# A serial mixer between two matmul passes: the decay branch on its own semaphore, interleaved with the convolution's taps

## The chip, the cores and the metric

One core of one Trainium2 chip. The metric is the device time of one execution in microseconds, as the median of several runs.

## The reference

A two-layer graph network. Layer 0 ends in a slice-attention block whose 64 slice tokens go through a small state-space mixer; that mixer is where the change acts.

```python
def _hydra(u, in_w, conv_w, conv_b, dt_bias, A_log, Dp, fcD_w, norm_w, out_w):
    zxbcdt = u @ in_w.T                       # u: 64 tokens x 512
    z, xBC, dt = split(zxbcdt)                # 512, 512 + 2*64, 2*8
    dt = softplus(dt + dt_bias)               # two directions
    xBC = silu(causal_conv3(xBC) + conv_b)
    dA = exp(dt * -exp(A_log))
    # scan over 64 tokens, forward and backward: h = h*dA + dt*B*x ; y = C.h
    ...
    y = y_fw_shifted + y_bw_shifted + x_og * repeat(x_og @ fcD_w.T + Dp, P)
    yg = y * silu(z)
    yg = yg * rsqrt(mean(yg**2) + 1e-5) * norm_w
    return yg @ out_w.T
...
x = x + gnn0(layernorm(x), adj)               # adj @ ..., pass 1
x = x + slice_attention(layernorm(x))         # holds _hydra
x = x + gnn1(layernorm(x), x2, adj, adj, ...) # adj @ ..., pass 2
x = x + moe(layernorm(x))
```

## The kernel before

The 4096 x 4096 adjacency matrix is streamed twice in units of 128 x 1024, each split on the chip into a rounded part (ScalarE) and a rest (VectorE, every fourth one GpSimd) for three matmuls per product. Between the two passes stands the mixer, on one core and with data for 64 tokens only: its steps go back and forth between TensorE, VectorE and ScalarE, and one semaphore, "mixer", counts all of them in one order (the list MIXER). A step waits for the count of the step before it in that list. The scan over tokens is done as a matrix: the decays are spread over heads and tokens ("spread"), multiplied by a matrix of ones per direction on TensorE ("keep_ps"), scanned on VectorE ("scan") and multiplied by the product of C and B ("mix"). Behind the mixer, its result msl is multiplied with the kept slice weights ("deslice"), the second pass's first units are loaded, and the second pass follows. ScalarE rounds x2 and GpSimd forms its rest (x2h, x2l) as soon as ScalarE has done its last mixer step.

Of the kernel before, what the change touches and what calls it, by code (L numbers as in the profile page):

```python
# [9 lines left out]
ALU = mybir.AluOpType  # L10
ACT = mybir.ActivationFunctionType
# [42 lines left out]
def build_network(nc, A, out_t, scratch_xn, scratch_w):  # L54
# [7 lines left out]
    with ctx:  # L62
# [84 lines left out]
        def hs(n):  # L147
# [37 lines left out]
                 "exp", "plus", "recip", "silu", "x_ps", "dt_neg", "dt_exp", "dt_plus", "dt_ln", "dt", "dt_a", "dt_a_min",  # L185
                 "keep", "spread", "keep_ps", "scan", "skip", "xdt", "y_ps", "y",
                 "gated_raw", "square", "ms", "ms_ln", "ms_guess", "ms_n1", "ms_n2", "ms_root", "gated", "gated_ps",
                 "ygt", "ot_ps", "ott", "msl_ps", "msl"]

# [3 lines left out]
        def mixer_done(ins):  # L193
            ins.then_inc(sem("mixer"), 1)

# [247 lines left out]
        def _(pe):  # L443
# [127 lines left out]
            pe.wait_ge(sem("mixer_in"), 16 * 13)  # L571
            mixer_after(pe, "norm")
            for hb in range(HB):
                nc.tensor.transpose(ps[:, 2, hb * P:(hb + 1) * P], tn[:, hb, :], ident[:])
            for hb in range(HB):
                last = nc.tensor.matmul(ps[0:1, 3, hb * P:(hb + 1) * P], hrr[:, hb:hb + 1], ident[:], start=True, stop=True)
            mixer_done(last)
            mixer_after(pe, "slices")
            for h in range(HEADS):
                o = HP * (h % 2)  # L580
                dst = ps[o:o + HP, 0, (h // 2) * G:(h // 2 + 1) * G]
                nc.tensor.matmul(dst, wfxt[:, h * HP:(h + 1) * HP], slices_t[:, h * G:(h + 1) * G], start=True, stop=False)
                last = nc.tensor.matmul(dst, bfx[0:1, h * HP:(h + 1) * HP], rrow[0:1, h * G:(h + 1) * G],
                                        start=False, stop=True)
            mixer_done(last)
            mixer_after(pe, "st")
            for m in range(6):
                w, c = (P, DI + m * P) if m < 4 else (64, 2 * DI + (m - 4) * 64)
                for kb in range(4):
                    nc.tensor.matmul(ps[0:w, 2, m * 64:(m + 1) * 64], hin[:, kb, c:c + w], st_t[:, kb, 0:64],  # L590
                                     start=(kb == 0), stop=(kb == 3))
            for kb in range(4):
                last = nc.tensor.matmul(ps[:, 3, 0:16], st_t[:, kb, :], hin[:, kb, NIN - 16:NIN], start=(kb == 0), stop=(kb == 3))
            mixer_done(last)

            for kb in range(4):
                last = nc.tensor.matmul(ps[0:64, 4, :], st_t[:, kb, 0:64], hin[:, kb, 0:DI], start=(kb == 0), stop=(kb == 3))
            last.then_inc(sem("gate_step"), 1)
            mixer_after(pe, "silu")
            for mb in range(4):  # L600
                nc.tensor.transpose(ps[:, 2, mb * P:(mb + 1) * P], xtd[:, mb, :], ident[:])
            nc.tensor.matmul(ps[:, 7, 0:64], bt[0:64, :], ct[0:64, :], start=True, stop=True)
            for mb in range(4):
                last = nc.tensor.matmul(ps[0:64, 0, 0:HEADS], xtd[:, mb, 0:64], fcdt[:, mb, :], start=(mb == 0), stop=(mb == 3))
            mixer_done(last)
            mixer_after(pe, "spread")
            mixer_done(nc.tensor.matmul(ps[:, 5, :], sameside, decay.rearrange("p h t -> p (h t)"), start=True, stop=True))
            mixer_after(pe, "xdt")
            for h in range(HEADS):
                last = nc.tensor.matmul(ps[0:64, 6, h * HP:(h + 1) * HP], mix[:, h, :], xdt[:, h, :], start=True, stop=True)  # L610
            mixer_done(last)
            mixer_after(pe, "gated")
            for b in range(4):
                last = nc.tensor.transpose(ps[:, 2, b * 64:(b + 1) * 64], yy[0:64, b * P:(b + 1) * P], ident[0:64, 0:64])
            mixer_done(last)
            mixer_after(pe, "ygt")
            for ob in range(4):
                for b in range(4):
                    last = nc.tensor.matmul(ps[:, 7, ob * 64:(ob + 1) * 64], hout[:, b, ob * P:(ob + 1) * P], ygt[:, b, :],
                                            start=(b == 0), stop=(b == 3))  # L620
            mixer_done(last)
            mixer_after(pe, "ott")
            for h in range(HEADS):
                o = HP * (h % 2)
                last = nc.tensor.matmul(ps[o:o + G, 3, (h // 2) * D:(h // 2 + 1) * D], ott[o:o + HP, h // 2, :],
                                        outwt[o:o + HP, h // 2, :], start=True, stop=True)
            mixer_done(last)
# [185 lines left out]
        def _(act):  # L813
# [110 lines left out]
            act.wait_ge(sem("alog_step"), 1)  # L924
            nc.scalar.activation(hea, hvec[:, 1, :], ACT.Exp).then_inc(sem("alog_step"), 1)
            mixer_after(act, "tap2")
            nc.scalar.activation(xe[:, 0:4, :], xc[:, 0:4, :], ACT.Exp, scale=-1.0)
            mixer_done(nc.scalar.activation(xe[0:64, 4:6, :], xc[0:64, 4:6, :], ACT.Exp, scale=-1.0))
            act.wait_ge(sem("gate_step"), 1)
            nc.scalar.activation(ze[0:64, :], ps[0:64, 4, :], ACT.Exp, scale=-1.0).then_inc(sem("gate_step"), 1)  # L930
            mixer_after(act, "dt_neg")
            mixer_done(nc.scalar.activation(dtn, dtn, ACT.Exp, scale=-1.0))
            mixer_after(act, "dt_plus")
            mixer_done(nc.scalar.activation(dtl, dtn, ACT.Ln))
            mixer_after(act, "dt_a_min")
            mixer_done(nc.scalar.activation(dta, dta, ACT.Exp, scale=-1.0))
            mixer_after(act, "gated_raw")
            mixer_done(nc.scalar.activation(ze[0:64, :], yy[0:64, :], ACT.Square, accum_out=hss[0:64, :]))
            mixer_after(act, "ms")
            mixer_done(nc.scalar.activation(hln[0:64, :], hms[0:64, :], ACT.Ln))  # L940
            mixer_after(act, "ms_ln")
            mixer_done(nc.scalar.activation(hr0[0:64, :], hln[0:64, :], ACT.Exp, scale=-0.5))
# [133 lines left out]
        def _(dve):  # L1076
# [166 lines left out]
            dve.wait_ge(sem("sums_ok"), NB)  # L1243
            dve.wait_ge(sem("unit_used"), NU * NB)
            mixer_done(nc.vector.tensor_scalar(hden, sums[:, :, D], EPS, None, ALU.add))
            mixer_after(dve, "den")
            mixer_done(nc.vector.reciprocal(hrden, hden))
            mixer_after(dve, "rden")
            for hb in range(HB):
                nc.vector.tensor_scalar(tn[:, hb, :], sums[:, hb, 0:D], hrden[:, hb:hb + 1], None, ALU.mult)  # L1250
            mixer_done(nc.vector.tensor_tensor(hrr, sums[:, :, D], hrden, ALU.mult))
            dve.wait_ge(sem("mixer_in"), 16 * 13)

            nc.vector.tensor_scalar(hvec[:, 1, :], hvec[:, 1, :], 88.0, None, ALU.min).then_inc(sem("alog_step"), 1)
            mixer_after(dve, "slices_ps")
            nc.vector.tensor_copy(slices_t[:], ps[:, 2, :])
            mixer_done(nc.vector.tensor_copy(rrow[0:1, :], ps[0:1, 3, :]))
            mixer_after(dve, "st_ps")
            mixer_done(nc.vector.tensor_copy(st_t[:].rearrange("p b (r g) -> p b r g", r=2),
                                             ps[:, 0, 0:256].rearrange("p (b g) -> p b g", b=4).unsqueeze(2)  # L1260
                                             .to_broadcast([P, 4, 2, G])))
            mixer_after(dve, "in_ps")
            nc.vector.memset(xp[:, :, 0:2], 0.0)
            nc.vector.tensor_copy(xp[:, 0:4, 2:66], ps[:, 2, 0:256].rearrange("p (b g) -> p b g", b=4))
            nc.vector.tensor_copy(xp[0:64, 4:6, 2:66], ps[0:64, 2, 256:384].rearrange("p (b g) -> p b g", b=2))
            nc.vector.tensor_tensor(dtu[0:64, :], ps[0:64, 3, 0:8], hvec[0:64, 0, :], ALU.add)
            mixer_done(nc.vector.tensor_tensor(dtu[64:P, :], ps[64:P, 3, 8:16], hvec[64:P, 0, :], ALU.add))

            for tap, before_step in ((2, "pad"), (1, "tap0"), (0, "tap1")):
                mixer_after(dve, before_step)  # L1270
# [76 lines left out]
            for b in range(4):  # L1347
                last = nc.vector.tensor_scalar(ygt[:, b, :], ps[:, 2, b * 64:(b + 1) * 64], normw[:, b:b + 1], None, ALU.mult)
# [454 lines left out]
```

## Time and profile before

| | before |
|---|---|
| median of 3 runs | 1257.17 us (1255.12 to 1259.05) |
| profiled execution, its own time | 1257.33 us |
| span of its trace | 1255.6 us |
| granted TensorE clock, mean | 0.919 |
| busy share PE / DVE / ACT / POOL | 86% / 64% / 49% / 38% |

Busy time of the engines around the mixer, by stretches of the trace (microseconds from the start of the span; columns as the head line says, with the number of instructions in brackets, the granted TensorE clock as a share of full speed, and the share of the DMA engines):

```profile
core 0: us, PE busy (x) PEld busy (x) DVE busy (x) ACT busy (x) POOL busy (x), PEclk, DMA share, GB/s
487.00:497.00 10.00, 6.85 (x49) 5.92 (x47) 2.90 (x12) 2.00 (x4) 0.21 (x1) 0.84 0.08 25
497.00:516.00 19.00, 17.66 (x89) 15.33 (x90) 1.47 (x4) 0.00 (x0) 0.00 (x0) 0.50 0.00 1
516.00:541.00 25.00, 11.22 (x40) 5.09 (x38) 18.80 (x47) 1.83 (x6) 0.00 (x0) 0.64 0.00 0
541.00:557.00 16.00, 9.80 (x53) 8.97 (x52) 4.45 (x14) 4.64 (x5) 8.86 (x1) 0.50 0.00 1
557.00:566.00 9.00, 8.94 (x16) 3.66 (x16) 2.71 (x4) 2.12 (x2) 0.00 (x0) 0.79 0.64 235
```

### The profile page before, as it was taken

The numbers are of one execution on the slowest core, as the hardware profiler recorded it, in microseconds if no ns is written. First come the engines' busy times: TensorE is split into PE (matmuls) and PEld (weight loads), VectorE is DVE, ScalarE is ACT, GpSimd is POOL, SyncE is SP. The second block draws the span as 40 slices with busy tenths as digits, with TensorE's granted clock in tenths as the row PEclk, the third lists the DMA queues.
The fourth block names the chain that finished last, engine by engine and source line by source line (L and its number), as shares of the span: only waits on it lengthen the run. The fifth ranks groups of instructions, "written<-read, shape, count | busy, mean of one in ns | idle before, by whom it ended". The sixth has DMA issues, their size and how long they took to land.

```text
span 1255.6 us, 16703 instructions
## 1 busy us (share of the span) xinstructions
PE 1079.4 (86%) x4803; PEld 833.8 (66%) x4803; DVE 809.5 (64%) x1906; ACT 618.1 (49%) x1134; POOL 480.4 (38%) x435
## 2 busy tenths in 40 slices
PE   5999879897889876668999999999999961999982
PEld 4777657576667664444878787777878741888761
DVE  4999857877777664538546474564746533777764
ACT  3888755555555541025444444444444420777760
POOL 1777736645674552022001312213032122355561
PEclk9999889999989896659999999999999995999995
DMA  7930186665766635010665655646466412576645
GB/s 252 424 135 0 57 280 214 210 205 188 224 210 200 193 126 174 1 67 17 234 218 153 216 184 199 232 155 218 153 219 224 141 51 86 214 249 234 233 157 211
DMA packets 65950, 224.78 MB, mean 179 GB/s; under 512 B 12177, under 2 KB 13873, under 8 KB 59634
## 3 DMA queue, kind: packets, MB, share of 16 engines
q1 hardware_dynamic: 60338, 211.82, 50.0%
q0 software_dynamic: 4992, 10.36, 2.3%
q10 hardware_dynamic: 576, 2.10, 0.4%
q8 instruction: 17, 0.28, 0.1%
q14 instruction: 27, 0.22, 0.1%
HBM read 185.80 MB, written 38.45 MB: 179 GB/s over the span
## 4 chain that ended last, share of the span: by engine, by line
PE 51%; issue 16%; DVE 14%; POOL 11%; DMA 3%; ACT 3%; SPq 0%; DVEq 0%; POOLq 0%; ACTq 0%
PE ps L258 13%; PE ps L260 13%; PE ps L259 13%; POOL scratch_y L1740 3%; DVE t_al L247 3%; POOL t_al L247 2%; DVE t_acc L1159 2%; POOL t_lg L1645 2%; PE ps L668 2%; PE ps L669 2%; PE ps L546 1%; DMA t_raw<-in_adjt 1%; POOL t_lg L1650 1%; ACT t_ah L239 1%; DVE t_acc L1156 1%
## 5 line engine op out<-in xcount | busy, mean ns | idle before, releaser
L247 DVE TENSOR_TENSOR t_al<-t_raw,t_ah 128x1024 fp32r<-128x1024 f32 x224 | 296.0, 1328 | 226.8 <-ACT t_ah L239 226.5
L239 ACT ACTIVATE t_ah<-t_raw 128x1024 fp32r<-128x1024 f32 x256 | 267.9, 1055 | 241.3 <-PE ps L260 198.0
L1714 POOL DMA_INDIRECT scratch_slots<-t_xs,t_sli x64 | 67.5, 1055 | 171.2 <-DVE t_sli L1487 154.2
L258 PE MATMUL ps<-t_ah,t_x0h 128*128 128x512 f32 x256 | 123.1, 481 | 8.8 <-DVE t_al L247 5.5
L247 POOL TENSOR_TENSOR t_al<-t_raw,t_ah 128x1024 fp32r<-128x1024 f32 x32 | 86.3, 2697 | 111.9 <-ACT t_ah L239 111.9
L1740 POOL DMA_INDIRECT scratch_y<-t_yo,t_idx x92 | 88.8, 965 | 83.2 <-ACT t_yo L1047 61.6
L258 PE MATMUL ps<-t_ah,t_x2h 128*128 128x512 f32 x256 | 115.0, 449 | 3.2 <-issue 3.2
L259 PE MATMUL ps<-t_al,t_x0h 128*128 128x512 f32 x256 | 106.3, 415 | 0.0
L260 PE MATMUL ps<-t_ah,t_x0l 128*128 128x512 f32 x256 | 106.0, 414 | 0.0
L260 PE MATMUL ps<-t_ah,t_x2l 128*128 128x512 f32 x256 | 100.6, 393 | 0.0
L258 PE MATMUL ps<-t_ah,t_xnh 128*128 128x512 f32 x256 | 100.5, 392 | 0.0
L260 PE MATMUL ps<-t_ah,t_xnl 128*128 128x512 f32 x256 | 100.2, 391 | 0.0
L259 PE MATMUL ps<-t_al,t_x2h 128*128 128x512 f32 x256 | 100.2, 391 | 0.0
L259 PE MATMUL ps<-t_al,t_xnh 128*128 128x512 f32 x256 | 99.7, 390 | 0.0
L857 ACT ACTIVATE t_prod<-ps,t_node 128x128 f32<-128x128 f32 x256 | 69.8, 387 | 12.6 <-PE ps L260 10.7
L1030 ACT ACTIVATE t_gel<-ps,t_wbuf 128x512 f32<-128x512 f32 x92 | 63.3, 688 | 24.0 <-PE ps L260 23.7
L258 PEld LDWEIGHTS ps<-t_ah,t_x0h 128*128 128x128 f32 x256 | 52.3, 204 | 26.5 <-issue 17.1
L258 PE MATMUL ps<-t_w2h,t_hth 128*128 128x512 f32 (+1 forms) x160 | 61.7, 385 | 8.2 <-DVE t_acc L1159 6.0
L1645 POOL TENSOR_TENSOR t_lg<-t_lg,t_smx 128x512 f32<-128x512 f32 x32 | 52.8, 1658 | 41.4 <-DVE t_smx L1209 41.4
L1580 DVE TENSOR_TENSOR t_gelo<-t_gel,t_geh 128x512 fp32r<-128x512 f32 x92 | 63.7, 692 | 3.2
L259 PEld LDWEIGHTS ps<-t_al,t_x0h 128*128 128x128 f32 x256 | 52.3, 204 | 15.2 <-issue 6.7
L260 PE MATMUL ps<-t_w2h,t_htl 128*128 128x512 f32 (+1 forms) x160 | 60.7, 381 | 0.0
(329 smaller groups left out, 2314.5 us busy)
## 6 DMA issues: line engine op xcount, KB each, us to landing
t_raw<-in_adjt SPq DMA_DIRECT2D x256, 512.0 KB, 4.1
t_wbuf<-scratch_weights SPq DMA_DIRECT2D x23, 1028.0 KB, 5.1
scratch_slots<-t_zi SPq DMA_DIRECT2D x16, 1056.0 KB, 25.3
scratch_weights<-t_wst SPq DMA_DIRECT2D x8, 1028.0 KB, 5.9
t_xr<-scratch_slots SPq DMA_DIRECT2D x23, 264.0 KB, 4.9
t_hin<-in_hin SPq DMA_DIRECT2D x1, 2336.0 KB
t_res<-in_xt SPq DMA_DIRECT2D x1, 2048.0 KB, 17.7
t_m1raw<-in_m SPq DMA_DIRECT2D x8, 256.0 KB, 6.0
```

Source lines behind the costliest of these rows:

```text
L239: nc.scalar.activation(ah[:, s, :], raw[:, s, :], ACT.Copy).then_inc(sem("rounded"), 1)
L247: which.tensor_tensor(al[:, s, :], raw[:, s, :], ah[:, s, :].bitcast(F32), ALU.subtract).then_inc(lo_sem(u), 1)
L258: nc.tensor.matmul(o, wh, mh, start=start, stop=False)
L259: nc.tensor.matmul(o, wh, ml, start=False, stop=False)
L260: return nc.tensor.matmul(o, wl, mh, start=False, stop=stop)
L668: nc.tensor.matmul(ps[:, 4, :], mlp[:, layer, :], g1[:], start=True, stop=True).then_inc(sem("mlp_ps"), 1)
L857: last = nc.scalar.activation(prod[:, q % 2, i, :], ps[:, 5 + i // 4, (i % 4) * D:(i % 4 + 1) * D], ACT.Copy, scale=node[:, par, q, k:k + 1])
L1030: nc.scalar.activation(gel[:, k % 4, :], ps[:, k % 4, :], ACT.Gelu, bias=wbuf[:, i % NX, c:c + 1])\
L1580: nc.vector.tensor_tensor(gelo[:, k % 4, :], gel[:, k % 4, :], geh[:, k % 4, :].bitcast(F32), ALU.subtract)\
L1645: nc.gpsimd.tensor_tensor(hg(lg[:, q, :]), hg(lg[:, q, :]), smx[:, q, :].unsqueeze(2).to_broadcast([P, HEADS, G]), ALU.subtract).then_inc( ...
L1714: nc.gpsimd.indirect_dma_start(out=xg, out_offset=bass.IndirectOffsetOnAxis(ap=sli[:, c, q:q + 1].bitcast(U32), axis=0), in_=xs[:, c, q, : ...
L1740: nc.gpsimd.indirect_dma_start(out=ybuf, out_offset=bass.IndirectOffsetOnAxis(ap=idx[:, i, r:r + 1].bitcast(U32), axis=0), in_=yo[:, i % 2 ...
```

## The change

The steps of the decay branch (dt, its softplus, the decay and its exponential, "spread", "keep_ps", "scan") leave the list MIXER and get a list and a semaphore of their own, KEEP and "keep". The mixer's code of each engine is put in a function of a slot t, called for t from 16 to 47 in order; this only orders the instructions of each engine. The matmul of the decays writes PSUM bank 6 in place of bank 5. TensorE's and VectorE's waits for the mixer's loads stand a step later.

```diff
-  MIXER = [..., "tap0", "tap1", "tap2", "exp", "plus", "recip", "silu", "x_ps", "dt_neg", "dt_exp", "dt_plus", "dt_ln",
-           "dt", "dt_a", "dt_a_min", "keep", "spread", "keep_ps", "scan", "skip", "xdt", ...]
+  MIXER = [..., "tap0", "tap1", "tap2", "exp", "plus", "recip", "silu", "x_ps", "mix", "xdt", ...]
+  KEEP = ["dt_neg", "dt_exp", "dt_plus", "dt_ln", "dt", "dt_a", "dt_a_min", "keep", "spread", "keep_ps", "scan"]
 # TensorE, in order
   transposes of tn ("slices_ps")           - behind the wait for the loads   + ahead of it
   ... st_ps, in_ps, z
+  keep_after(pe, "spread")
+  keep_done(nc.tensor.matmul(ps[:, 6, :], sameside, decay, start=True, stop=True))
   mixer_after(pe, "silu")
   ... transposes of xtd, B x C, fcdt       ("x_ps")
-  mixer_after(pe, "spread")
-  mixer_done(nc.tensor.matmul(ps[:, 5, :], sameside, decay, start=True, stop=True))
   mixer_after(pe, "xdt")
 # ScalarE, in order
-  xe = exp(-xc) ("exp");  ze = exp(-z);  dtn = exp(-dtn);  dtl = ln(dtn);  dta = exp(-dta)
+  dtn = exp(-dtn);  dtl = ln(dtn);  ze = exp(-z);  dta = exp(-dta);  xe = exp(-xc) ("exp")
 # VectorE, in order
-  hvec clamp ahead of the slice copies
+  hvec clamp behind the slice copies
   in_ps -> xp, dtu
-  tap 2; tap 1; tap 0
-  xe + 1; 1 / xe; xtd, bt, ct ("silu")
-  gate of z: ze + 1; 1 / ze; z * zs
-  dt_neg; dt_plus; dt; dt_a; dt_a_min
-  mix = 0; decay = perm0 * dta ("spread")
-  scan
+  dt_neg; tap 2
+  dt_plus; tap 1
+  dt; dt_a; dt_a_min; tap 0
+  mix = 0; decay = perm0 * dta ("spread"); xe + 1
+  1 / xe; xtd, bt, ct ("silu")
+  scan
+  gate of z: ze + 1; 1 / ze; z * zs
   mix; fcs; xdt; xo
   y; gated; norm; ygt; ott; msl
```

## Rows read from the trace of the kernel before

**Rows 1.** Timeline, VectorE: start us, busy us, engine, line, operation, tiles [idle before, releaser]

```profile
521.30 0.29 DVE L1281 TENSOR_SCALAR t_hsc<-t_hsc 128x256 f32<-128x256 f32 x1 [0.68 <-ACT t_hsc L928]
...
530.29 0.17 DVE L1302 TENSOR_SCALAR t_hsc<-t_hsc 128x8 f32<-128x8 f32 x1 [0.27 <-ACT t_hsc L932]
530.73 0.17 DVE L1304 SCALAR_TENSOR_TENSOR t_hsc<-t_hsc 128x8 f32<-128x8 f32 x1 [0.28 <-ACT t_hsc L934]
...
531.72 0.48 DVE L1312 MEMSET t_hsc<- 128x512 f32 x1 [0.41 <-ACT t_hsc L936]
...
534.91 1.22 DVE L1317 TENSOR_TENSOR_SCAN t_hsc<-ps,t_hcst 128x512 f32<-128x512 f32 x1 [2.17 <-PE ps L607]
```

**Rows 2.** Timeline of ScalarE, z's exponential and the second pass's first split

```profile
521.33 0.59 ACT L930 ACTIVATE t_hin<-ps 64x512 f32<-64x512 f32 x1
...
562.18 1.06 ACT L239 ACTIVATE t_ah<-t_raw 128x1024 fp32r<-128x1024 f32 x1 [14.77 <-issue]
```

**Rows 3.** Timeline of TensorE, first matmuls of the output stage

```profile
557.03 8.94 PE L636 MATMUL ps<-t_sw_t,t_pre 128*128 128x512 f32 x16 [0.79 <-DVE t_pre L1353]
```

More of the change, by code:

```diff
@@ L194, in mixer_done, with keep_after, keep_done @@
             ins.then_inc(sem("mixer"), 1)
+        def keep_after(eng, step):
+            eng.wait_ge(sem("keep"), KEEP.index(step) + 1)
+        def keep_done(ins):
+            ins.then_inc(sem("keep"), 1)
         def pairs(b):
@@ L568, in _ @@
                 post1(slot, NB - 1)
[L571 to L604, printed above, removed]
@@ L605, in _ @@
-            mixer_done(last)
-            mixer_after(pe, "spread")
[L607 to L626, printed above, removed]
@@ L627, in _, with mixer_pe @@
-            mixer_done(last)
+            def mixer_pe(t):
+                if t == 18:
+                    mixer_after(pe, "norm")
+                    for hb in range(HB):
+                        nc.tensor.transpose(ps[:, 2, hb * P:(hb + 1) * P], tn[:, hb, :], ident[:])
+                    for hb in range(HB):
+                        last = nc.tensor.matmul(ps[0:1, 3, hb * P:(hb + 1) * P], hrr[:, hb:hb + 1], ident[:], start=True, stop=True)
+                    mixer_done(last)
+                if t == 20:
+                    pe.wait_ge(sem("mixer_in"), 16 * 13)
+                    mixer_after(pe, "slices")
+                    for h in range(HEADS):
+                        o = HP * (h % 2)
+                        dst = ps[o:o + HP, 0, (h // 2) * G:(h // 2 + 1) * G]
+                        nc.tensor.matmul(dst, wfxt[:, h * HP:(h + 1) * HP], slices_t[:, h * G:(h + 1) * G], start=True, stop=False)
+                        last = nc.tensor.matmul(dst, bfx[0:1, h * HP:(h + 1) * HP], rrow[0:1, h * G:(h + 1) * G],
+                                                start=False, stop=True)
+                    mixer_done(last)
+                if t == 21:
+                    mixer_after(pe, "st")
+                    for m in range(6):
+                        w, c = (P, DI + m * P) if m < 4 else (64, 2 * DI + (m - 4) * 64)
+                        for kb in range(4):
+                            nc.tensor.matmul(ps[0:w, 2, m * 64:(m + 1) * 64], hin[:, kb, c:c + w], st_t[:, kb, 0:64],
+                                             start=(kb == 0), stop=(kb == 3))
+                    for kb in range(4):
+                        last = nc.tensor.matmul(ps[:, 3, 0:16], st_t[:, kb, :], hin[:, kb, NIN - 16:NIN], start=(kb == 0), stop=(kb == 3))
+                    mixer_done(last)
+                    for kb in range(4):
+                        last = nc.tensor.matmul(ps[0:64, 4, :], st_t[:, kb, 0:64], hin[:, kb, 0:DI], start=(kb == 0), stop=(kb == 3))
+                    last.then_inc(sem("gate_step"), 1)
+                if t == 27:
+                    keep_after(pe, "spread")
+                    keep_done(nc.tensor.matmul(ps[:, 6, :], sameside, decay.rearrange("p h t -> p (h t)"), start=True, stop=True))
+                if t == 32:
+                    mixer_after(pe, "silu")
+                    for mb in range(4):
+                        nc.tensor.transpose(ps[:, 2, mb * P:(mb + 1) * P], xtd[:, mb, :], ident[:])
+                    nc.tensor.matmul(ps[:, 7, 0:64], bt[0:64, :], ct[0:64, :], start=True, stop=True)
+                    for mb in range(4):
+                        last = nc.tensor.matmul(ps[0:64, 0, 0:HEADS], xtd[:, mb, 0:64], fcdt[:, mb, :], start=(mb == 0), stop=(mb == 3))
+                    mixer_done(last)
+                if t == 35:
+                    mixer_after(pe, "xdt")
+                    for h in range(HEADS):
+                        last = nc.tensor.matmul(ps[0:64, 6, h * HP:(h + 1) * HP], mix[:, h, :], xdt[:, h, :], start=True, stop=True)
+                    mixer_done(last)
+                if t == 40:
+                    mixer_after(pe, "gated")
+                    for b in range(4):
+                        last = nc.tensor.transpose(ps[:, 2, b * 64:(b + 1) * 64], yy[0:64, b * P:(b + 1) * P], ident[0:64, 0:64])
+                    mixer_done(last)
+                if t == 42:
+                    mixer_after(pe, "ygt")
+                    for ob in range(4):
+                        for b in range(4):
+                            last = nc.tensor.matmul(ps[:, 7, ob * 64:(ob + 1) * 64], hout[:, b, ob * P:(ob + 1) * P], ygt[:, b, :],
+                                                    start=(b == 0), stop=(b == 3))
+                    mixer_done(last)
+                if t == 44:
+                    mixer_after(pe, "ott")
+                    for h in range(HEADS):
+                        o = HP * (h % 2)
+                        last = nc.tensor.matmul(ps[o:o + G, 3, (h // 2) * D:(h // 2 + 1) * D], ott[o:o + HP, h // 2, :],
+                                                outwt[o:o + HP, h // 2, :], start=True, stop=True)
+                    mixer_done(last)
@@ L628, in _ @@
+            for t in range(NU, 3 * NU):
+                mixer_pe(t)
             mixer_after(pe, "msl")
@@ L921, in _ @@
                 post1(slot, NB - 1)
[L924 to L939, printed above, removed]
@@ L940, in _, with mixer_act @@
-            mixer_done(nc.scalar.activation(hln[0:64, :], hms[0:64, :], ACT.Ln))
-            mixer_after(act, "ms_ln")
-            mixer_done(nc.scalar.activation(hr0[0:64, :], hln[0:64, :], ACT.Exp, scale=-0.5))
+            def mixer_act(t):
+                if t == 19:
+                    act.wait_ge(sem("alog_step"), 1)
+                    nc.scalar.activation(hea, hvec[:, 1, :], ACT.Exp).then_inc(sem("alog_step"), 1)
+                if t == 23:
+                    keep_after(act, "dt_neg")
+                    keep_done(nc.scalar.activation(dtn, dtn, ACT.Exp, scale=-1.0))
+                if t == 24:
+                    keep_after(act, "dt_plus")
+                    keep_done(nc.scalar.activation(dtl, dtn, ACT.Ln))
+                    act.wait_ge(sem("gate_step"), 1)
+                    nc.scalar.activation(ze[0:64, :], ps[0:64, 4, :], ACT.Exp, scale=-1.0).then_inc(sem("gate_step"), 1)
+                if t == 25:
+                    keep_after(act, "dt_a_min")
+                    keep_done(nc.scalar.activation(dta, dta, ACT.Exp, scale=-1.0))
+                    mixer_after(act, "tap2")
+                    nc.scalar.activation(xe[:, 0:4, :], xc[:, 0:4, :], ACT.Exp, scale=-1.0)
+                    mixer_done(nc.scalar.activation(xe[0:64, 4:6, :], xc[0:64, 4:6, :], ACT.Exp, scale=-1.0))
+                if t == 36:
+                    mixer_after(act, "gated_raw")
+                    mixer_done(nc.scalar.activation(ze[0:64, :], yy[0:64, :], ACT.Square, accum_out=hss[0:64, :]))
+                if t == 37:
+                    mixer_after(act, "ms")
+                    mixer_done(nc.scalar.activation(hln[0:64, :], hms[0:64, :], ACT.Ln))
+                    mixer_after(act, "ms_ln")
+                    mixer_done(nc.scalar.activation(hr0[0:64, :], hln[0:64, :], ACT.Exp, scale=-0.5))
@@ L944, in _ @@
+            for t in range(NU, 3 * NU):
+                mixer_act(t)
             act.wait_ge(sem("sums_ok"), NB)
@@ L1240, in _, with tap @@
                 post1(slot, NB - 1)
[L1243 to L1269, printed above, removed]
+            def tap(k, before_step):
                 mixer_after(dve, before_step)
@@ L1272, in _ @@
                     w = P if m < 4 else 64
-                    src, o = xp[0:w, m, tap:tap + 64], xc[0:w, m, :]
-                    if tap == 2:
+                    src, o = xp[0:w, m, k:k + 64], xc[0:w, m, :]
+                    if k == 2:
                         last = nc.vector.tensor_scalar(o, src, convw[0:w, m, 2:3], convw[0:w, m, 3:4], ALU.mult, ALU.add)
                     else:
-                        last = nc.vector.scalar_tensor_tensor(o, src, convw[0:w, m, tap:tap + 1], o, ALU.mult, ALU.add)
+                        last = nc.vector.scalar_tensor_tensor(o, src, convw[0:w, m, k:k + 1], o, ALU.mult, ALU.add)
@@ L1278, in _ @@
                 mixer_done(last)
-            mixer_after(dve, "exp")
-            nc.vector.tensor_scalar(xe[:, 0:4, :], xe[:, 0:4, :], 1.0, None, ALU.add)
-            mixer_done(nc.vector.tensor_scalar(xe[0:64, 4:6, :], xe[0:64, 4:6, :], 1.0, None, ALU.add))
-            mixer_after(dve, "plus")
-            nc.vector.reciprocal(xe[:, 0:4, :], xe[:, 0:4, :])
-            mixer_done(nc.vector.reciprocal(xe[0:64, 4:6, :], xe[0:64, 4:6, :]))
-            mixer_after(dve, "recip")
-            for r in range(2):
-                nc.vector.tensor_tensor(xtd[:, :, r * 64:(r + 1) * 64], xc[:, 0:4, :], xe[:, 0:4, :], ALU.mult)
-                nc.vector.tensor_tensor(bt[0:64, r * 64:(r + 1) * 64], xc[0:64, 4, :], xe[0:64, 4, :], ALU.mult)
@@ L1309, in _ @@
-            mixer_after(dve, "dt_a")
-            mixer_done(nc.vector.tensor_scalar(dta, dta, 200.0, None, ALU.min))
-            mixer_after(dve, "keep")
-            nc.vector.memset(mix, 0.0)
-            mixer_done(nc.vector.tensor_tensor(decay, perm0.unsqueeze(1).to_broadcast([P, HEADS, 64]),
-                                               dta.unsqueeze(2).to_broadcast([P, HEADS, 64]), ALU.mult))
-            mixer_after(dve, "keep_ps")
-            mixer_done(nc.vector.tensor_tensor_scan(scan.rearrange("p h t -> p (h t)"), ps[:, 5, :], rperm, 0.0,
-                                                    ALU.mult, ALU.add))
@@ L1341, in _ @@
-            mixer_done(nc.vector.tensor_tensor(hr2[0:64, :], hr1[0:64, :], hms[0:64, :], ALU.mult))
-            mixer_after(dve, "ms_n2")
-            mixer_done(nc.vector.scalar_tensor_tensor(hrs[0:64, :], hr2[0:64, :], 1.5, hr0[0:64, :], ALU.add, ALU.mult))
-            mixer_after(dve, "ms_root")
-            mixer_done(nc.vector.tensor_scalar(yy[0:64, :], yy[0:64, :], hrs[0:64, :], None, ALU.mult))
-            mixer_after(dve, "gated_ps")
-            for b in range(4):
-                last = nc.vector.tensor_scalar(ygt[:, b, :], ps[:, 2, b * 64:(b + 1) * 64], normw[:, b:b + 1], None, ALU.mult)
@@ L1349, in _, with mixer_dve @@
-            mixer_done(last)
-            mixer_after(dve, "ot_ps")
-            mixer_done(nc.vector.tensor_copy(ott.rearrange("p b t -> p (b t)"), ps[:, 7, 0:256]))
-            mixer_after(dve, "msl_ps")
-            mixer_done(nc.vector.tensor_copy(msl[:], ps[:, 3, :]))
+            def mixer_dve(t):
+                if t == 16:
+                    dve.wait_ge(sem("sums_ok"), NB)
+                    dve.wait_ge(sem("unit_used"), NU * NB)
+                    mixer_done(nc.vector.tensor_scalar(hden, sums[:, :, D], EPS, None, ALU.add))
+                    mixer_after(dve, "den")
+                    mixer_done(nc.vector.reciprocal(hrden, hden))
+                    mixer_after(dve, "rden")
+                    for hb in range(HB):
+                        nc.vector.tensor_scalar(tn[:, hb, :], sums[:, hb, 0:D], hrden[:, hb:hb + 1], None, ALU.mult)
+                    mixer_done(nc.vector.tensor_tensor(hrr, sums[:, :, D], hrden, ALU.mult))
+                if t == 18:
+                    mixer_after(dve, "slices_ps")
+                    nc.vector.tensor_copy(slices_t[:], ps[:, 2, :])
+                    mixer_done(nc.vector.tensor_copy(rrow[0:1, :], ps[0:1, 3, :]))
+                    dve.wait_ge(sem("mixer_in"), 16 * 13)
+                    nc.vector.tensor_scalar(hvec[:, 1, :], hvec[:, 1, :], 88.0, None, ALU.min).then_inc(sem("alog_step"), 1)
+                if t == 20:
+                    mixer_after(dve, "st_ps")
+                    mixer_done(nc.vector.tensor_copy(st_t[:].rearrange("p b (r g) -> p b r g", r=2),
+                                                     ps[:, 0, 0:256].rearrange("p (b g) -> p b g", b=4).unsqueeze(2)
+                                                     .to_broadcast([P, 4, 2, G])))
+                if t == 22:
+                    mixer_after(dve, "in_ps")
+                    nc.vector.memset(xp[:, :, 0:2], 0.0)
+                    nc.vector.tensor_copy(xp[:, 0:4, 2:66], ps[:, 2, 0:256].rearrange("p (b g) -> p b g", b=4))
+                    nc.vector.tensor_copy(xp[0:64, 4:6, 2:66], ps[0:64, 2, 256:384].rearrange("p (b g) -> p b g", b=2))
+                    nc.vector.tensor_tensor(dtu[0:64, :], ps[0:64, 3, 0:8], hvec[0:64, 0, :], ALU.add)
+                    mixer_done(nc.vector.tensor_tensor(dtu[64:P, :], ps[64:P, 3, 8:16], hvec[64:P, 0, :], ALU.add))
+                    mixer_after(dve, "pad")
+                    keep_done(nc.vector.scalar_tensor_tensor(dtn, dtu, -1.0, dtu, ALU.mult, ALU.max))
+                    tap(2, "pad")
+                if t == 23:
+                    keep_after(dve, "dt_exp")
+                    keep_done(nc.vector.tensor_scalar(dtn, dtn, 1.0, None, ALU.add))
+                    tap(1, "tap0")
+                if t == 24:
+                    keep_after(dve, "dt_ln")
+                    keep_done(nc.vector.scalar_tensor_tensor(dtv, dtu, 0.0, dtl, ALU.max, ALU.add))
+                    keep_after(dve, "dt")
+                    dve.wait_ge(sem("alog_step"), 2)
+                    keep_done(nc.vector.tensor_tensor(dta, hea, dtv, ALU.mult))
+                    keep_after(dve, "dt_a")
+                    keep_done(nc.vector.tensor_scalar(dta, dta, 200.0, None, ALU.min))
+                    tap(0, "tap1")
+                if t == 26:
+                    keep_after(dve, "keep")
+                    nc.vector.memset(mix, 0.0)
+                    keep_done(nc.vector.tensor_tensor(decay, perm0.unsqueeze(1).to_broadcast([P, HEADS, 64]),
+                                                      dta.unsqueeze(2).to_broadcast([P, HEADS, 64]), ALU.mult))
+                    mixer_after(dve, "exp")
+                    nc.vector.tensor_scalar(xe[:, 0:4, :], xe[:, 0:4, :], 1.0, None, ALU.add)
+                    mixer_done(nc.vector.tensor_scalar(xe[0:64, 4:6, :], xe[0:64, 4:6, :], 1.0, None, ALU.add))
+                if t == 27:
+                    mixer_after(dve, "plus")
+                    nc.vector.reciprocal(xe[:, 0:4, :], xe[:, 0:4, :])
+                    mixer_done(nc.vector.reciprocal(xe[0:64, 4:6, :], xe[0:64, 4:6, :]))
+                if t == 29:
+                    mixer_after(dve, "recip")
+                    for r in range(2):
+                        nc.vector.tensor_tensor(xtd[:, :, r * 64:(r + 1) * 64], xc[:, 0:4, :], xe[:, 0:4, :], ALU.mult)
+                        nc.vector.tensor_tensor(bt[0:64, r * 64:(r + 1) * 64], xc[0:64, 4, :], xe[0:64, 4, :], ALU.mult)
+                    mixer_done(nc.vector.tensor_tensor(ct[0:64, :], xc[0:64, 5, :], xe[0:64, 5, :], ALU.mult))
+                    keep_after(dve, "keep_ps")
+                    keep_done(nc.vector.tensor_tensor_scan(scan.rearrange("p h t -> p (h t)"), ps[:, 6, :], rperm, 0.0,
+                                                           ALU.mult, ALU.add))
+                if t == 30:
+                    dve.wait_ge(sem("gate_step"), 2)
+                    nc.vector.tensor_scalar(ze[0:64, :], ze[0:64, :], 1.0, None, ALU.add).then_inc(sem("gate_step"), 1)
+                    dve.wait_ge(sem("gate_step"), 3)
+                    nc.vector.reciprocal(zs[0:64, :], ze[0:64, :]).then_inc(sem("gate_step"), 1)
+                    dve.wait_ge(sem("gate_step"), 4)
+                    nc.vector.tensor_tensor(zs[0:64, :], ps[0:64, 4, :], zs[0:64, :], ALU.mult).then_inc(sem("gate_step"), 1)
+                if t == 33:
+                    mixer_after(dve, "x_ps")
+                    keep_after(dve, "scan")
+                    nc.vector.tensor_tensor(mix[0:64, :, 1:64], scan[0:64, :, 0:63],
+                                            ps[0:64, 7, 0:63].unsqueeze(1).to_broadcast([64, HEADS, 63]), ALU.mult)
+                    nc.vector.tensor_tensor(mix[64:P, :, 0:63], scan[64:P, :, 62::-1],
+                                            ps[64:P, 7, 1:64].unsqueeze(1).to_broadcast([64, HEADS, 63]), ALU.mult)
+                    mixer_done(nc.vector.tensor_tensor(fcs[0:64, :], ps[0:64, 0, 0:8], hvec[0:64, 2, :], ALU.add))
+                    mixer_after(dve, "mix")
+                    nc.vector.tensor_tensor(xdt, heads(ps[:, 2, :]), dtv.unsqueeze(2).to_broadcast([P, HEADS, HP]), ALU.mult)
+                    mixer_done(nc.vector.tensor_tensor(heads(xo[0:64, :]), heads(ps[0:64, 2, :]),
+                                                       fcs[0:64, :].unsqueeze(2).to_broadcast([64, HEADS, HP]), ALU.mult))
+                if t == 35:
+                    mixer_after(dve, "y_ps")
+                    mixer_done(nc.vector.tensor_tensor(yy[0:64, :], ps[0:64, 6, :], xo[0:64, :], ALU.add))
+                    mixer_after(dve, "y")
+                    dve.wait_ge(sem("gate_step"), 5)
+                    mixer_done(nc.vector.tensor_tensor(yy[0:64, :], yy[0:64, :], zs[0:64, :], ALU.mult))
+                if t == 36:
+                    mixer_after(dve, "square")
+                    mixer_done(nc.vector.tensor_scalar(hms[0:64, :], hss[0:64, :], 1.0 / DI, EPS, ALU.mult, ALU.add))
+                if t == 38:
+                    mixer_after(dve, "ms_guess")
+                    mixer_done(nc.vector.scalar_tensor_tensor(hr1[0:64, :], hr0[0:64, :], -0.5, hr0[0:64, :], ALU.mult, ALU.mult))
+                    mixer_after(dve, "ms_n1")
+                    mixer_done(nc.vector.tensor_tensor(hr2[0:64, :], hr1[0:64, :], hms[0:64, :], ALU.mult))
+                    mixer_after(dve, "ms_n2")
+                    mixer_done(nc.vector.scalar_tensor_tensor(hrs[0:64, :], hr2[0:64, :], 1.5, hr0[0:64, :], ALU.add, ALU.mult))
+                    mixer_after(dve, "ms_root")
+                    mixer_done(nc.vector.tensor_scalar(yy[0:64, :], yy[0:64, :], hrs[0:64, :], None, ALU.mult))
+                if t == 40:
+                    mixer_after(dve, "gated_ps")
+                    for b in range(4):
+                        last = nc.vector.tensor_scalar(ygt[:, b, :], ps[:, 2, b * 64:(b + 1) * 64], normw[:, b:b + 1], None, ALU.mult)
+                    mixer_done(last)
+                if t == 42:
+                    mixer_after(dve, "ot_ps")
+                    mixer_done(nc.vector.tensor_copy(ott.rearrange("p b t -> p (b t)"), ps[:, 7, 0:256]))
+                if t == 44:
+                    mixer_after(dve, "msl_ps")
+                    mixer_done(nc.vector.tensor_copy(msl[:], ps[:, 3, :]))
@@ L1354, in _ @@
+            for t in range(NU, 3 * NU):
+                mixer_dve(t)
             dve.wait_ge(sem("small_in"), 16 * 13)
```

39 lines of the change are left out of this document (1 added, 38 removed).

## The prediction

> Where the change acts, no engine is full: the mixer is one serial chain, and it sets the start of everything behind it. The first matmul of the output stage starts 0.79 us after VectorE's last copy of the mixer [rows 3], and the reloads that are released with it let ScalarE go on only at 562.18 us [rows 2]. So what the chain loses comes off the end, if nothing else takes over.
>
> Inside the chain VectorE is the limit between the convolution and the mixed product. Its work there stays the same; what can go are its waits: 0.68 us for the gate exponential of the convolution, 0.27, 0.28 and 0.41 us for ScalarE's three small steps of the step sizes, and 2.17 us for the decay matmul, together 3.81 us [rows 1]. Placed between the taps, ScalarE's steps run under the taps; the decay matmul runs under the reciprocal and products, and the scan no longer waits for it.
>
> One wait comes new. ScalarE now does the gate's exponential of z before the decay exponential, and z's exponential cannot start before 521.33 us and is followed by the next step about 0.6 us later [rows 2]. VectorE's taps ended at 520.62 (521.30 less 0.68 [rows 1]); with five small operations of about 0.17 us between them they end at about 521.5, and the decay exponential at about 522.15. That leaves an idle stretch of some 0.6 us. Net: 3.81 - 0.6 = 3.2 us. The other engine orders (transposes ahead of the load wait, the clamp of the decay rates after the slice copy) move nothing on the chain, since both were ready. The store of x2's rest ends with the same step of the chain as before and moves along.
>
> The strongest way to no gain: TensorE's share of busy time near the output stage changes and its clock stays at the lower level through the first deslicing matmuls, some 3 us more, so that the time stays at about 1257.5 us.
>
> I forecast 1254.0 us, range 1250.8 to 1256.6. The gain is just under 0.3% (3.8 us), so faster by over 0.3% has 0.34, within 0.3% 0.60, slower 0.06.

## The result and the profile after

| | before | after |
|---|---|---|
| median of 9 runs | 1256.85 us (1252.66 to 1259.05) | 1252.96 us (1249.91 to 1253.39) |
| profiled execution, its own time | 1257.33 us | 1253.39 us |
| span of its trace | 1255.6 us | 1251.6 us |

The ratio is 0.9969, 95% interval 0.9955 to 0.9982: 3.9 us faster (2.3 to 5.7), by 0.31%. The interval is wide beside the gain, so the traces have to carry the reading.

These are the rows of VectorE in the changed kernel, from the copy of the projection into xp to the last product ahead of y's matmul. They answer to [rows 1]:

```profile
513.76 0.41 DVE L1308 COPY t_hsc<-ps 128x256 f32<-128x256 f32 x1 [10.92 <-issue]
...
514.44 0.17 DVE L1311 TENSOR_TENSOR t_hsc<-ps,t_hvec 64x8 f32<-64x8 f32 x1
514.64 0.17 DVE L1313 SCALAR_TENSOR_TENSOR t_hsc<-t_hsc 128x8 f32<-128x8 f32 x1
514.73 1.41 DVE L1278 TENSOR_SCALAR t_hsc<-t_hsc,t_convw 128x64 f32<-128x64 f32 x6
516.07 0.15 DVE L1317 TENSOR_SCALAR t_hsc<-t_hsc 128x8 f32<-128x8 f32 x1
516.18 1.25 DVE L1280 SCALAR_TENSOR_TENSOR t_hsc<-t_hsc,t_convw 128x64 f32<-128x64 f32 x6
...
517.83 1.25 DVE L1280 SCALAR_TENSOR_TENSOR t_hsc<-t_hsc,t_convw 128x64 f32<-128x64 f32 x6
519.59 0.48 DVE L1330 MEMSET t_hsc<- 128x512 f32 x1 [0.52 <-ACT t_hsc L957]
519.99 0.63 DVE L1331 TENSOR_TENSOR t_slices_t<-t_hcst,t_hsc 128x512 f32<-128x512 f32 x1
520.54 0.28 DVE L1334 TENSOR_SCALAR t_hsc<-t_hsc 128x256 f32<-128x256 f32 x1
...
524.76 1.22 DVE L1347 TENSOR_TENSOR_SCAN t_hsc<-ps,t_hcst 128x512 f32<-128x512 f32 x1
...
532.49 0.67 DVE L1366 TENSOR_TENSOR t_hin<-ps,t_hsc 64x512 f32<-64x512 f32 x1
```

Of the five waits in [rows 1] none is left; the scan has no bracket at all. One wait is new, 0.52 us before the decay is spread. From the start of the first row to the end of the last it is 533.16 - 513.76 = 19.40 us. Call this the stretch. In the kernel before it took 539.02 - 515.73 = 23.29 us, between these two rows:

```profile
515.73 0.41 DVE L1264 COPY t_hsc<-ps 128x256 f32<-128x256 f32 x1 [10.92 <-issue]
...
538.35 0.67 DVE L1328 TENSOR_TENSOR t_hin<-ps,t_hsc 64x512 f32<-64x512 f32 x1
```

ScalarE of the changed kernel: z's exponential stands ahead of the decay exponential and waits for z's matmuls. The last row is the second pass's first split; it starts 5.57 us earlier than before (it answers to [rows 2]):

```profile
518.73 0.59 ACT L954 ACTIVATE t_hin<-ps 64x512 f32<-64x512 f32 x1 [2.27 <-PE ps L607]
519.23 0.20 ACT L957 ACTIVATE t_hsc<-t_hsc 128x8 f32<-128x8 f32 x1
...
556.61 1.06 ACT L245 ACTIVATE t_ah<-t_raw 128x1024 fp32r<-128x1024 f32 x1 [15.08 <-issue]
```

TensorE of the changed kernel, the first matmuls of the output stage, and what it waits for behind them (the first row answers to [rows 3]):

```profile
551.16 8.56 PE L655 MATMUL ps<-t_sw_t,t_pre 128*128 128x512 f32 x16 [0.79 <-DVE t_pre L1396]
560.86 0.66 PE L664 MATMUL ps<-t_ident,t_g 128*128 128x128 f32 x4 [1.14 <-DVE t_g L1409]
```

TensorE's matmuls of z, the decay matmul and the first matmul of pass 2, before and after:

```profile
515.60 5.69 PE L597 MATMUL ps<-t_hin,t_st_t 128*64 128x512 f32 x8
532.80 2.07 PE L607 MATMUL ps<-t_slices_t,t_hcst 128*128 128x512 f32 x2 [5.30 <-DVE t_slices_t L1313]
595.44 0.77 PE L258 MATMUL ps<-t_ah,t_x2h 128*128 128x512 f32 x1 [3.20 <-issue]
```

```profile
513.63 5.06 PE L607 MATMUL ps<-t_hin,t_st_t 128*64 128x512 f32 x8
520.68 1.12 PE L611 MATMUL ps<-t_slices_t,t_hcst 128*128 128x512 f32 x2 [1.98 <-DVE t_slices_t L1331]
589.86 0.77 PE L264 MATMUL ps<-t_ah,t_x2h 128*128 128x512 f32 x1 [3.20 <-issue]
```

The spans of the two traces differ by 4.0 us. By landmarks: the copy into xp comes 1.97 us earlier, the stretch is 3.89 us shorter, from its end to the first matmul of pass 2 it takes 0.28 us more (56.70 against 56.42), and from there to the end 1.58 us more (661.7 against 660.2). Only the 3.89 us lie where VectorE's and ScalarE's steps were moved. Of the 1.97 us ahead, 1.35 lie in the projection by W_fx, where TensorE's clock differed. TensorE before and after, in three windows around the projection by W_fx (columns: window, us, PE busy (instructions), granted clock, DMA share, GB/s):

```profile
492.00:496.00 4.00, 1.66 (x14) 0.98 0.00 0
496.00:500.00 4.00, 2.63 (x14) 0.50 0.00 0
500.00:504.00 4.00, 4.00 (x21) 0.50 0.00 0
```

```profile
492.00:496.00 4.00, 1.62 (x12) 1.00 0.00 0
496.00:500.00 4.00, 2.96 (x22) 0.93 0.00 0
500.00:504.00 4.00, 3.22 (x16) 0.50 0.00 0
```

From 496 to 500 us the granted clock was 0.93 in the changed kernel's profile, most of it at the upper level (2.4 GHz), and 0.50 in the other, the lower level (1.2 GHz). Whether the change did this is the second question of the experiments.

### The profile page after: what moved, and what is told of

Read it like the earlier page. It is cut to its first block, busy times and chain, and to the rows that moved or that the text cites. A ratio compares the mean times of both kernels' runs of the same rounds, so it can differ in the third digit from the quotient of the medians.

```text
span 1251.6 us, 16704 instructions
## 1 busy us (share of the span) xinstructions
PE 1077.5 (86%) x4803; PEld 832.9 (67%) x4803; DVE 806.0 (64%) x1906; ACT 618.0 (49%) x1134; POOL 482.4 (39%) x435
## 4 chain that ended last, share of the span: by engine, by line
PE 50%; issue 16%; DVE 14%; POOL 11%; DMA 4%; ACT 3%; SPq 1%; DVEq 0%; POOLq 0%; ACTq 0%
PE ps L264 13%; PE ps L266 13%; PE ps L265 13%; POOL scratch_y L1786 3%; DVE t_al L253 3%; POOL t_al L253 2%; DVE t_acc L1188 2%; POOL t_lg L1691 2%; PE ps L687 2%; PE ps L688 2%; DMA t_raw<-in_adjt 2%; ACT t_ah L245 1%; POOL t_lg L1696 1%; PE ps L552 1%; DVE t_acc L1185 1%
```

## The experiments

Theory 1: the gain is VectorE's waits in the stretch, and each microsecond of it goes through to the end. Rival A: part comes from the second semaphore or the earlier transposes by themselves. Rival B: TensorE's clock makes and takes the difference, and the mixer's gain is given back in part or whole. The kernel before was run beside each group of kernels, with medians of 1254.83 and 1254.87 us, 2 us under the 1256.85 us of the result; so times are compared by ratio. The changed kernel was not among them; its ratio is the one of the result.

### Own count, old order

```diff
 # the changed kernel, second semaphore kept
 # VectorE: gate of z; then dt_neg, dt_plus, dt, dt_a, dt_a_min, spread, scan   (none between the taps)
 # TensorE: the decay matmul behind x_ps;  ScalarE: exp(-xc), exp(-z), then the three small steps
```

> The changed kernel with its second semaphore, PSUM bank 6, the transposes ahead of the load wait and the later clamp, but with all decay steps back where they stood before: behind the gate of z, the decay matmul behind x_ps, ScalarE's exponentials in the old order. Theory 1 (the gain is VectorE's waits, and only the placement takes them away): the stretch from VectorE's copy of the projection into xp to the end of xo takes the 23.3 us of before again (19.4 in the changed kernel), and the time is that of the kernel before, 1256.9 us within 1.5. Rival A (part of the gain comes from the separate count or from the transposes issued ahead of the load wait): the time stays near 1254.5 to 1255.5, and the stretch ahead of the copy is 1.5 us shorter than before, as it was in the changed kernel. Rival B (that 1.5 us was the moment at which TensorE's clock fell, by chance): the stretch ahead of the copy lies anywhere between the two, whatever the kernel.

Measured: ratio 1.0014 (1.0000 to 1.0029), median 1256.0 us. The stretch takes 23.37 us, with the five waits of before to a hundredth; the last of them, on VectorE:

```profile
533.86 1.22 DVE L1353 TENSOR_TENSOR_SCAN t_hsc<-ps,t_hcst 128x512 f32<-128x512 f32 x1 [2.17 <-PE ps L619]
```

The semaphore, the bank, the earlier transposes and the later clamp bring nothing alone: rival A falls. The 1.4 us of the projection by W_fx are gone too, although its code is the changed kernel's: from the copy of the slices to the copy of st_t it takes 7.96 us here, 7.89 before, 6.54 after. Over all eight profiles this distance is 6.5 us in four and 7.9 to 8.0 us in four, and both lengths occur with the old and with the new instruction order ahead of it. So this part belongs to the execution, not to the change.

### The gate over the decay matmul, on the single count

```diff
 # the kernel before, VectorE
-  gate of z (ze + 1; 1/ze; z * zs)
   dt_neg; dt_plus; dt; dt_a; dt_a_min; spread
+  gate of z
   scan
```

> The kernel before with one move: VectorE does the gate of z (4.4 us) while TensorE does the decay matmul, in place of ahead of the decay steps. One semaphore, all else as before. Theory 1: the wait of 2.17 us in front of the scan is gone, the three waits for ScalarE's small steps stay (about 0.96 us) and so does that of 0.68 us; the stretch from the copy to the end of xo takes 21.1 us, and the time is about 1254.8 us, a little over half of the gain. Rival B (the end is set by TensorE's clock, and the mixer's waits are given back later): the stretch shortens but the time stays at 1256.9 us within 0.7.

Measured: ratio 1.0006 (0.9992 to 1.0020), and the stretch got longer, 23.90 us. Both expectations missed it. VectorE in this kernel:

```profile
525.22 0.21 DVE L1290 TENSOR_TENSOR t_hsc<-t_hsc 64x64 f32<-64x64 f32 x1
528.21 0.17 DVE L1293 SCALAR_TENSOR_TENSOR t_hsc<-t_hsc 128x8 f32<-128x8 f32 x1 [2.78 <-PE ps L604]
...
535.46 1.21 DVE L1317 TENSOR_TENSOR_SCAN t_hsc<-ps,t_hcst 128x512 f32<-128x512 f32 x1
```

The wait of 2.17 us before the scan went as expected, but 2.78 us appeared before dt_neg: 2.78 - 2.17 = 0.61 us, which is what the stretch gained in length. dt_neg reads dtu, which had been ready for about 12 us. It waits because x_ps stands ahead of it in the one count, and x_ps is TensorE's. The gate had covered this wait.

### The same move, on the own count

```diff
 # own count, old order; VectorE
-  gate of z
   dt_neg; dt_plus; dt; dt_a; dt_a_min; spread
+  gate of z
   scan
```

> The kernel with the old order but the decay steps on their own count (decay steps behind silu, none between the taps), with the gate of z moved between the spreading of the decay and the scan: the same move that on the single count brought a wait of 2.78 us for TensorE's x_ps ahead of the first decay step. Theory 1, refined (the single count ties the first decay step to x_ps, the own count unties it, and only then can work be put over the decay matmul): no wait ahead of the first decay step, none before the scan, and the stretch from the copy into xp to the end of xo takes 23.4 - 2.2 = 21.2 us, where the single count gave 23.9; the time lies about 2.1 us under the kernel before, by 0.17%. Rival (the x_ps matmuls hold VectorE up whatever the count, through their results or TensorE's order): a wait of over 2 us shows elsewhere, at the mixed product or before the scan, and the stretch stays at 23.4 to 23.9 us with the time of before.

Measured: ratio 0.9988 (0.9977 to 0.9998); the stretch takes 21.09 us, 2.28 us less than on the own count in old order and 2.81 us less than the same move on the single count. VectorE: no wait ahead of dt_neg, those for ScalarE left (the three small ones and the 0.68), none before the scan:

```profile
524.12 0.15 DVE L1331 SCALAR_TENSOR_TENSOR t_hsc<-t_hsc 128x8 f32<-128x8 f32 x1
524.55 0.17 DVE L1333 TENSOR_SCALAR t_hsc<-t_hsc 128x8 f32<-128x8 f32 x1 [0.28 <-ACT t_hsc L954]
...
531.35 1.20 DVE L1352 TENSOR_TENSOR_SCAN t_hsc<-ps,t_hcst 128x512 f32<-128x512 f32 x1
```

Neither the count nor this move brings anything alone; together they do.

### The scan at once

```diff
 # the changed kernel, VectorE
   mix = 0; spread
+  scan
   xe + 1; 1 / xe; xtd, bt, ct
-  scan
```

> The changed kernel with the scan moved ahead, right behind the spreading of the decay, so that VectorE waits for the decay matmul again; the taps still cover ScalarE's small steps. Theory 1 (the largest part of the gain is the decay matmul's wait, hidden under the reciprocal and the products): a wait of 1.3 us before the scan if TensorE's clock is at its upper level there, 2.2 us if at the lower; the stretch takes 20.7 to 21.6 us in place of 19.4, and the time is 1.3 to 2.2 us over the changed kernel's, some 0.13% to 0.2% under the kernel before. Rival (the interleaving with the taps is what brings the gain): the stretch stays within 0.3 us of 19.4.

Measured: ratio 0.9977 (0.9963 to 0.9990); the stretch takes 20.48 us, 1.08 more than in the changed kernel. The wait for the decay matmul is back, at TensorE's upper clock level, where it took 1.12 us (2.07 at the lower level in the kernel before):

```profile
522.78 1.12 PE L611 MATMUL ps<-t_slices_t,t_hcst 128*128 128x512 f32 x2 [1.98 <-DVE t_slices_t L1331]
```

```profile
523.95 1.22 DVE L1334 TENSOR_TENSOR_SCAN t_hsc<-ps,t_hcst 128x512 f32<-128x512 f32 x1 [1.22 <-PE ps L611]
```

The stretch came out just under the expected 20.7 to 21.6 us. The wait that has to be hidden thus depends on the clock that the matmul meets: 1.22 us here, 2.17 in the old order. This goes with the placement: in all four kernels with the decay steps between the taps the matmul follows z's matmuls by 0.9 to 2.0 us and took 1.12 or 1.13 us at a granted clock of 1.00; in all four with them behind the convolution's products it took 2.07 or 2.08 us at 0.50.

### z's exponential last

```diff
 # the changed kernel, ScalarE
   dtn = exp(-dtn); dtl = ln(dtn)
-  ze = exp(-z)
   dta = exp(-dta); xe = exp(-xc)
+  ze = exp(-z)
```

> The changed kernel with ScalarE's exponential of z moved behind the decay exponential and the convolution's exponentials. Theory 1: the one wait that the change brought, 0.52 us before the decay is spread, goes; the stretch from the copy to the end of xo takes 18.9 us in place of 19.4, and the time falls by 0.5 us against the changed kernel, to about 1252.4 us. If instead the wait only moves behind the convolution's exponentials, the stretch stays at 19.4 us.

Measured: ratio 0.9965 (0.9946 to 0.9985); the stretch takes 18.95 us, 0.45 us less. The wait of 0.52 us is gone and none came behind it, VectorE again:

```profile
517.73 1.25 DVE L1280 SCALAR_TENSOR_TENSOR t_hsc<-t_hsc,t_convw 128x64 f32<-128x64 f32 x6
519.03 0.48 DVE L1330 MEMSET t_hsc<- 128x512 f32 x1
519.45 0.62 DVE L1331 TENSOR_TENSOR t_slices_t<-t_hcst,t_hsc 128x512 f32<-128x512 f32 x1
519.99 0.27 DVE L1334 TENSOR_SCALAR t_hsc<-t_hsc 128x256 f32<-128x256 f32 x1
```

By time it can't be told from the changed kernel (0.9969, 0.9955 to 0.9982); that the wait was ScalarE's order is shown by the trace. z's matmuls took 5.71 us in this execution, so that with the changed kernel's order the wait would have been longer than 0.52 us.

### Three more reciprocals

```diff
 # the changed kernel, VectorE, in the gate
+  for k in range(3): reciprocal(unused memory k, ze)      # 64 x 512 each
   reciprocal(zs, ze)
```

> The changed kernel with three additional reciprocals of 64 x 512 on VectorE ahead of the gate's own, into memory that nobody reads: a delay of 3 x 3.35 = 10.05 us put on the chain at the gate, and nothing else. Theory 1 (the mixer is one chain, and a microsecond in it is a microsecond at the end): 1253.0 + 10.0 = 1263.0 us, within 1. Rival B (about a third of what the mixer gains or loses is absorbed behind it, as 5.9 us gained at the mixer's end came out as 4.0 at the kernel's end): 1259.5 to 1260.

Measured: ratio 1.0032 (1.0010 to 1.0054). The stretch takes 29.03 us, 9.63 more than in the changed kernel and not 10.05: the gate's own reciprocal starts 9.69 us behind the first of the three, and took 3.29 us in place of 3.35:

```profile
525.70 9.77 DVE L1354 RECIPROCAL t_hin<-t_hin 64x512 f32<-64x512 f32 x3
535.39 3.29 DVE L1355 RECIPROCAL t_hin<-t_hin 64x512 f32<-64x512 f32 x1
```

By ratio the kernel is 0.63% or 7.9 us over the changed one. The interval of this kernel alone is 2.8 us to either side, so 9.6 is inside and the 6.5 to 7 of rival B too: the time doesn't decide between them. The trace is sharper, up to pass 2: from the end of the stretch to the first matmul of pass 2 it took 56.72 us here and 56.70 in the changed kernel. Nothing was absorbed there. From pass 2 to the end it took 2.1 us less than in the changed kernel (659.6 against 661.7). The next table has differences of that size without relation to the stretch, but one profile of each kernel can't exclude that a part is absorbed there.

### All of them together

| kernel | stretch, us | against 23.29 | time against before (ratio times 1254.9 us), us | end of stretch to pass 2, us | pass 2 to the end of the span, us |
|---|---|---|---|---|---|
| three more reciprocals | 29.03 | +5.7 | +4.0 (+1.3 to +6.8) | 56.72 | 659.6 |
| gate over matmul, single count | 23.90 | +0.6 | +0.8 (-1.0 to +2.5) | 56.52 | 658.9 |
| own count, old order | 23.37 | +0.1 | +1.8 (0.0 to +3.6) | 56.41 | 659.3 |
| gate over matmul, own count | 21.09 | -2.2 | -1.5 (-2.9 to -0.3) | 56.19 | 661.9 |
| scan at once | 20.48 | -2.8 | -2.9 (-4.6 to -1.3) | 56.59 | 658.5 |
| the change | 19.40 | -3.9 | -3.9 (-5.6 to -2.3) | 56.70 | 661.7 |
| z's exponential last | 18.95 | -4.3 | -4.4 (-6.8 to -1.9) | 56.22 | 657.5 |

For every kernel the interval of its time holds the change of its stretch. The way from there to pass 2 is the same within 0.5 us, in no order with the gain. Pass 2 to the end varies from 657.5 to 661.9 us without any relation to it (the kernel before: 660.2). This reads as the scatter of single executions: those of the kernel before alone ran from 1250.87 to 1262.96 us.

## Why the prediction was right, and where its sum was off

The main cause of the measured outcome: between the convolution and the mixed product VectorE stood still for 3.81 us in five places, waiting for TensorE's decay matmul (2.17), ScalarE's three small steps of the decay branch (0.96) and the convolution's exponentials (0.68). The new order puts other work of VectorE over all of them and leaves one wait of 0.52 us. The stretch from VectorE's copy of the projection into xp to the end of its last product ahead of y's matmul went from 23.29 to 19.40 us, by 3.89; the kernel's time by 3.9 us (2.3 to 5.7), from 1256.85 to 1252.96 us. The separate semaphore is what lets the order be changed: alone it brought nothing (23.37 us), and without it moving work over the decay matmul brought nothing either (23.90 us).

The forecast was 1254.0 us, made of the 1257.17 us known then less 3.2. That the time agrees to 1 us is partly luck: the kernel before had medians from 1254.83 to 1256.85 us at different times. The gain of 0.31% lies at the 0.3% that the forecast took as a line, with an interval from 0.18% to 0.45% on both sides of it.

- **The mixer is one serial chain and what it loses comes off the end: right up to the second pass, and not contradicted behind it.** Seven kernels with stretches from 18.95 to 29.03 us took 56.2 to 56.7 us from there to the second pass, and their times followed the stretch. GpSimd's forming of x2's rest moved along, from 547.48 to 541.61 us. With 9.63 us put into the stretch by three unneeded reciprocals the time rose by 7.9 us, with an interval that is too wide to tell one for one from a third absorbed.
- **The five waits go: right.** None is in the trace of the changed kernel. With the decay steps put back in the old place on the new semaphore, all five were back and the time was 0.14% (0.00 to 0.29) above the kernel before.
- **The decay matmul's wait, 2.17 us, is the largest part: right.** Hiding it alone, by VectorE's gate of z over it with the decay steps on a semaphore of their own, took 2.28 us off the stretch (23.37 to 21.09). In its new place, right behind z's matmuls, the matmul also meets a granted clock of 1.00 in place of 0.50 and takes 1.12 us in place of 2.07: with the scan put directly behind it the wait was 1.22 us. The decay steps between the taps brought the other 1.69 us (21.09 to 19.40): 0.96 + 0.68 - 0.52 = 1.12 us of waits, and 0.57 us of work that overlaps better.
- **VectorE's work in the stretch stays the same: not quite.** Without the waits it was 19.48 us before and 18.88 us after (23.29 - 3.81 and 19.40 - 0.52), 0.60 us less, as the small steps overlap with neighbours that don't read their result.
- **"Placed between the taps": only half the reason.** The prediction spoke of placement alone. The separate count is what permits it: with the gate of z moved over the decay matmul and all steps still on one semaphore, a wait of 2.78 us appeared before the first decay step, for TensorE's transposes and products of the convolution's result (x_ps), which that step does not read, and the kernel took 1.0006 of the time before.
- **One new wait of about 0.6 us: right,** 0.52 us measured, though its size is partly luck: both its start and its end came about half a microsecond earlier than the prediction had them. It is ScalarE's order: with z's exponential moved last, the wait was gone and the stretch took 18.95 us.
- **Net 3.2 us: too small by 0.7 us; the mis-sized step is when the decay can be spread.** The prediction had the taps end at about 521.5 and the decay exponential at about 522.15. Counted from the copy into xp (515.73 before, 513.76 after) that is 5.8 and 6.4 us; measured were 5.3 us for the taps' end and 5.8 us for the start of spreading. These 0.59 us come off the sum; the rest, 0.12 us, is work behind it that overlapped a little more.
  - What decided was z's exponential. It was taken to start as late as before, 5.6 us behind the copy. It started at 4.97: z's matmuls took 5.06 us, not 5.69, since TensorE's clock rose earlier in them (in their third microsecond the granted clock was 0.56, and 1.00 in the fourth; in the kernel before it was 0.50 in both). This is not the change's doing: the length is 5.7 us in three of the eight profiles and 4.9 to 5.1 in five, with the old and the new order among both. In an execution where they take 5.7 us, z's exponential comes 0.6 us later and the change brings about 3.3 us (3.89 - 0.63, an estimate from these rows; no run shows that pair).
  - The five small operations between the taps were taken at about 0.17 us each, 0.88 in all. They added 0.42 us: the taps ended 5.31 us behind the copy (519.07) against 4.89 before. By itself this did not change the sum, since VectorE waits for ScalarE behind the taps either way; it only makes that wait longer. A small step followed by a step that reads its result started the next 0.18 to 0.20 us later; followed by a tap that does not read it, 0.09 to 0.11 us later, and each tap lets the small step behind it start about 0.07 us before its own end. The Trainium skill, "VectorE: DVE Perf Modes", section "Two Vector instructions with no wait between them", says that a held instruction starts only when every earlier one has finished, and section "The DRAIN you can't avoid" that one that is not held starts earlier. The trace agrees with the latter, with 514.64 + 0.17 running into the tap's start at 514.73.
- **The other engine orders move nothing: right.** The own semaphore, earlier transposes and later clamp with the old order of the decay steps gave the old stretch, 23.37 us. That the projection by W_fx ahead of the stretch ran 1.4 us faster in the changed kernel's profile is TensorE's clock, which fell between 499 and 500 us there and at about 496 us before; the projection took 6.5 us in four and 7.9 to 8.0 in four of eight profiles, both with either order. The Trainium skill, "TensorE: Matmul & The Clock Gate", section "Part 1: The HAM clock gate", says of the clock's rise that its moment is not the same from run to run. These profiles agree for the rise, with z's matmuls at 5.06 or 5.7 us, and show the same of the fall, with the projection at 6.5 or 7.9 us.
- **The way to no gain, a clock that stays low in the output stage: did not happen.** The first 16 matmul records there took 8.56 us at a granted clock of 0.83, and 8.94 us at 0.79 before. A small part was lost in another place: the second pass's first loads let ScalarE go on 6.20 us behind the start of VectorE's last copy, in place of 5.90, so TensorE waited 1.14 us for VectorE (0.48 before). The other six profiles, with the same code there, had 5.35 to 6.19 us with either order, so nothing shows that the change did it.

That the two profiled spans differ by 4.0 us, close to the 3.89 of the stretch, is a coincidence: 1.97 us were gained ahead of it, and 0.28 and 1.58 us lost behind it. Only the 3.89 us could be moved by editing the order in the experiments, and by the estimate above 0.63 of them hang on the clock in z's matmuls.

## What to carry to other kernels

On one counting semaphore for a chain over several engines, each step waits for whatever stands ahead of it in the list, needed or not. Before moving work over a wait, ask what that work has been covering: here, moving the gate of z alone cost 2.78 us at one place to win 2.17 at another. A branch that reads none of the chain's results gets a count of its own and is placed, one small step at a time, between independent pieces that are longer than the other engine's answer.

When a change is worth 0.3% and single executions scatter by as much, measure the stretch that was edited, landmark to landmark, and see that the distance behind it stays the same. Here the stretch with the old order of steps took 23.29 and 23.37 us in two kernels, while the part from the second pass on varied by up to 4.4 us. Look inside the stretch for the clock too: by the estimate above, z's matmuls alone can move it by 0.6 us.

## What the runs showed of the hardware

- TensorE's granted clock changed between 1.00 and 0.50 (2.4 and 1.2 GHz) at different points of the same instruction sequence in different executions: from the copy of the slices to the copy behind the W_fx matmuls it took 6.5 or 7.9 us, z's matmuls 4.9 to 5.1 or 5.7 us. Each alone is larger than some effects that were looked for here.
- The decay matmul took 1.12 us at a granted clock of 1.00, up to 2.0 us behind z's matmuls, and 2.07 us at 0.50 in its old place. Here the placement decided, in all eight profiles.
- A reciprocal of 64 x 512 between steps that read each other's results took 3.35 us; three in a row that do not read each other took 9.77 us, 3.26 each.
- Behind a VectorE step of 128 x 8 the next one started 0.18 to 0.20 us later where it reads its result, and 0.09 to 0.11 us later where it does not.
